# A transformer layer on one core: affinities in four column quarters, and moved messages, loads, tables and residuals

## The chip, the cores and the metric

The kernel runs on one core of one Trainium2 chip. The metric is device time in microseconds (us) of one execution; the median of three runs of the kernel before stands below, beside one profiled execution.

## What is computed

The input `x` is 4 x 1024 tokens of 256 values. The layer adds causal attention with 16 heads of 16 values and a distance penalty for each head, then a mixture of 8 experts, of which each token takes one:

```python
x = x + attention(layernorm(x), q_w, k_w, v_w, o_w)      # softmax(q k / 4 - slope * distance, causal) v, then o_w
y = layernorm(x)
aff = y @ centroids.T                                    # 4096 x 8
eid = argmax(aff); alpha = sigmoid(sum(y * centroids[eid]))
xln = layernorm(y) * ln_g[eid] + ln_b[eid]
out = x + y + alpha * (relu(xln @ w1[eid] + b1[eid]) @ w2[eid] + b2[eid])
```

## The kernel before

The order of the work on each engine is written out by hand; the engines meet in counting semaphores. There are four stages.

**Projections** (to about 112 us). Eight chunks of 512 tokens, `chunk(b, f)`: VectorE (DVE) normalises the next chunk (L1048), TensorE (PE) turns it (`turn`, L1315), ScalarE (ACT) copies it, PE makes q and k (L1381) and v (L1398). Each q and k is split into three bf16 parts, which SyncE (SP) stores to DRAM (L583). SP also loads the next chunk's tokens (`load_x`, L541) and, from the stored parts, one group's operands (`load_group`, 13 loads, L568 to L573). At the start PE waits for the identity, the three weights and four small tables (L1345), turns the tables into `tabT` and waits for ScalarE's copy of them.

**Maxima of group 0** (to about 131 us): PE makes scores and VectorE takes row maxima of them.

**Sixteen groups** `group(n)` of four heads, each in 12 steps s. In each step PE makes this group's scores for the exponential (`exp_scores`, L1422), four score chunks of the next group for the maxima (`score_chunk`, L1369), and the values of the step two before (`values`, L1441: weights of 32 columns, so that four heads stand on the four column quarters of the array). VectorE takes the chunks' maxima (L1070, L1073), ScalarE the exponentials (L959), GpSimd (POOL) the causal mask (L773). PSUM has eight banks: 0 to 3 for the exponentials, 6 for the values, and the ring 7, 4, 5 for all other jobs. `ring_jobs` lists these in the order in which PE makes them, and `ring_free` lets each wait until the job three places earlier in the list has been read: a chunk by VectorE's maximum, a "proj" by VectorE's residual, a "list" by VectorE's sum, an "out", "yt" or "aff" by a ScalarE copy.

Between these stand the steps of finished chunks of 512 tokens, in pairs of groups: an even group n turns the attention (steps 7, 9) and projects the first half of its message (step 11); the odd group after it projects the second half (step 1), adds the residuals (`residual`, VectorE, L1126, after the first maximum of steps 0 and 2), normalises on GpSimd, turns y (`turn_y`, steps 9 and 10, copies of ScalarE in steps 10 and 11) and makes the affinities (step 11, `affinity`, L1501: tokens as 128 x 128 weights, 8 columns of centroids moving); the next even group picks the experts; the odd one after it fills the token lists (step 5) and adds them (`add_list`, VectorE, L1172, after the second maximum of step 6). Groups 5, 7, 9, 11 and 13 are the odd ones with a message that still have a next group's chunks beside them; 7, 9, 11 and 13 add a list too.

**Tail and experts** (from about 676 us). The last two chunks' messages, affinities, ranks and lists are made in a chain, GpSimd gathers tokens by expert (L836), and 39 tiles of 128 tokens go through the expert's two products (`up`, L1666; `down`, L1684). `up` waits until the expert's number of `w_ready` is reached. SP gives these in one loop (L658 to L660), after it has waited for the third gather and issued the loads of experts 5 to 7.

Of the kernel before, what the change touches and what calls it, by code (L numbers as in the profile page):

```python
# [21 lines left out]
P = 128  # L22
# [69 lines left out]
def ring_jobs():  # L92

    yield "maxima", 0, 0
    for n in range(NG):
        one, two, three, four = (chunk_in(n, stage) for stage in range(4))
        is_last = n == NG - 1
        for s in range(NS):
# [19 lines left out]
            if s in (9, 10) and two is not None:  # L118
                yield "yt", two, s - 9
# [18 lines left out]
    yield "yt", CH - 2, 1  # L138
    yield "aff", CH - 2, 0
    yield "yt", CH - 1, 0  # L140
    yield "yt", CH - 1, 1
    yield "aff", CH - 1, 0
# [53 lines left out]
def layer_kernel(nc, x, wq, wk, wv, wo, cent, ln_g, ln_b, w1, b1, w2, b2,  # L196
# [9 lines left out]
    with ctx:  # L206
# [18 lines left out]
        tabT = sb("tabT", [P, TABS], F32)  # L225
        b2r = sb("b2r", [P, E * D], F32)
# [104 lines left out]
        weights_in = sem("weights_in")  # L331
        CONSTS = 13
# [53 lines left out]
        yt_ready, yt_sb = sem("yt_ready"), sem("yt_sb")  # L386
        aff_ready, aff_sb = sem("aff_ready"), sem("aff_sb")
# [150 lines left out]
        def _(sp):  # L538
# [5 lines left out]
            sp.dma_start(identF[:, :], ident).then_inc(weights_in, 16)  # L544
# [30 lines left out]
            def chunk(b, f, last):  # L575

                if not (isinstance(b, int) and b == B - 1):
                    sp.wait_ge(xn_s, 2 * b + f + 1)
                    load_x(b + 1, f)
                for i in range(4):  # L580
                    sp.wait_ge(part3_s, 8 * b + 4 * f + i + 1)
                    dst = qk_dram[i // 2, :, bass.ds(b * D + (i % 2) * P, P), f * HALF:(f + 1) * HALF]
                    sp.dma_start(dst.rearrange("a p t -> p a t"),  # L583
                                 parts[:, f, i].rearrange("p (a t) -> p a t", a=3)).then_inc(parts_out[f], 16)
                if isinstance(b, int) and (b, f) == (0, 1):
# [4 lines left out]
            chunks_of(sp, chunk)  # L590
# [61 lines left out]
            sp.sem_inc(packed_done, 1)  # L652
            sp.wait_ge(gat_in[UNROLL - 1], 16)
# [3 lines left out]
            for e in range(E):  # L657
# [7 lines left out]
        def _(pool):  # L665
# [5 lines left out]
            pool.memset(onesB[:, :], 1.0)  # L671
            for e in range(E):
# [186 lines left out]
        def _(act):  # L859
# [8 lines left out]
            act.wait_ge(tab_ready, 1)  # L868
            act.copy(tabT[:, :], ps[:, 6, 0:TABS]).then_inc(tab_sb, 1)  # L869

# [19 lines left out]
            chunks_of(act, chunk)  # L890

# [29 lines left out]

            def copy_aff(j):
                act.wait_ge(aff_ready, j + 1)
                after(act, pick_s, j - 1)
                act.copy(affs[:, j % 2].rearrange("p t e -> p (t e)"),
                         ps[:, RING_BANK["aff", j, 0], 0:TC * E]).then_inc(aff_sb, 1)
# [6 lines left out]
            def group(n, u):  # L933
                one, two, three = (chunk_in(n, stage) for stage in range(3))
                for s in range(NS):
# [11 lines left out]
                    if s in (10, 11) and two is not None:  # L947
                        copy_yt(two, s - 10)
# [85 lines left out]
        def _(dve):  # L1034
# [45 lines left out]
            def step_maxima(n, s, between=None):  # L1080
# [35 lines left out]
            dve.wait_ge(fill, 1)  # L1116
            for f in range(2):
# [56 lines left out]
            def group(n, u):  # L1174
                two, three, four = (chunk_in(n, stage) for stage in range(1, 4))
                for s in range(NS):
                    def between(h):
# [4 lines left out]
                        if two is not None:  # L1182
                            if s in (0, 2) and h == 0:
# [5 lines left out]
                        if four is not None and s == 6 and h == 1:  # L1189
                            add_list(four)  # L1190
                        if three is not None:
                            if s == 1:
# [6 lines left out]
                    else:  # L1199
                        for h in range(HG):  # L1200
# [112 lines left out]
        def _(pe):  # L1313
# [4 lines left out]
            pe.wait_ge(weights_in, 16 * 8)  # L1318
# [10 lines left out]
            transpose(ps[:, 6, 0:TABS], tabs[0:TABS, :], TABS).then_inc(tab_ready, 1)  # L1329
            pe.wait_ge(tab_sb, 1)  # L1330
# [3 lines left out]
            def ring_free(*job):  # L1334
# [17 lines left out]
                elif kind == "yt":  # L1352
                    pe.wait_ge(yt_sb, 2 * n + at + 1)
                elif kind == "aff":
# [408 lines left out]
```

## Time and profile before

| | before |
|---|---|
| median of 3 runs (lowest, highest) | 1057.79 us (1057.52, 1058.68) |
| the profiled execution, its span | 1057.02 us, 1055.2 us |
| PE busy | 965.0 us, 91% of the span |
| weight loads of PE (PEld) | 517.9 us, 49% |
| DVE busy | 674.4 us, 64% |
| ACT busy | 468.3 us, 44% |
| POOL busy | 447.6 us, 42% |
| mean granted clock of TensorE | 0.958 of 2.4 GHz |

A busy PE is not PE at its peak, since matmuls are pipelined and their ends are modelled: what PE lost is read from its waits, and what an instruction costs in a stream from the distance between starts. A wait is put down to whoever released it last.

### The profile page before, as it was taken

To read this page: it belongs to the slowest core of one execution; us is meant where nothing else is said; L and a number is where in the kernel's file an instruction comes from. 1 tells how busy PE (TensorE), PEld (TensorE's weight loads), DVE (VectorE), ACT (ScalarE), POOL (GpSimd) and SP (SyncE) were. 2 spreads that over 40 slices of the span, in tenths; PEclk is the share of its full clock that TensorE was granted. 3 is DMA by queue.
4 is the path that set the end of the run, shared out by engine and by line. 5 is a ranking of instruction groups with operands and counts; after the bars stand their busy time and mean duration, and the time that the engine had idled before them with its cause. 6 is when DMAs were issued, how large, how long until landed. Compare 5 with 4: busy or idle time off the path is not lost. (4 is left out here: it accounts for less than half of the span.)

```text
span 1055.2 us, 18246 instructions
## 1 busy us (share of the span) xinstructions
PE 965.0 (91%) x5473; PEld 517.9 (49%) x5474; DVE 674.4 (64%) x2124; ACT 468.3 (44%) x861; POOL 447.6 (42%) x754
## 2 busy tenths in 40 slices
PE   5989899999999899899899999853999999999996
PEld 3555333333434343434344344542667667667664
DVE  4576988888887777777777874271444444444442
ACT  2433166666666457566656666430222222222221
POOL 4444223333266574676656667721222222222231
PEclk9999689999999998999999999955999999999999
DMA  6764655433456417407524517747111111111100
GB/s 215 158 227 150 121 62 63 62 44 57 46 63 95 69 22 120 63 7 120 62 48 78 61 47 234 217 124 257 47 50 45 36 53 41 44 52 32 40 20 4
DMA packets 68011, 88.52 MB, mean 84 GB/s; under 512 B 9900, under 2 KB 52255, under 8 KB 67747
## 3 DMA queue, kind: packets, MB, share of 16 engines
q1 hardware_dynamic: 62948, 75.04, 35.1%
q0 software_dynamic: 4992, 12.61, 3.9%
q8 instruction: 36, 0.59, 0.3%
q14 instruction: 35, 0.28, 0.1%
HBM read 63.88 MB, written 26.10 MB: 85 GB/s over the span
## 5 line engine op out<-in xcount | busy, mean ns | idle before, releaser
L959 ACT ACTIVATE arena<-ps 128x1024 f32<-128x1024 f32 (+3 forms) x384 | 295.6, 813 | 133.8 <-PE ps L1422 132.5
L1070 DVE CUSTOM_DVE_ANT_0 ps<-ps,maskF 128x512 f32<-128x512 f32 (+3 forms) x512 | 242.1, 512 | 75.3 <-PE ps L1369 71.5
L1369 PE MATMUL ps<-arena 99*128 99x512 bf16 (+3 forms) x768 | 236.2, 343 | 30.5 <-DVE mx L1070 9.3
L1422 PE MATMUL ps<-arena 102*128 102x512 bf16 (+3 forms) x768 | 193.2, 333 | 0.9 <-DVE mx L1070 0.7
L1369 PEld LDWEIGHTS ps<-arena 99*128 99x128 bf16 x768 | 74.2, 98 | 227.9 <-DVE mx L1070 88.6
L1073 DVE TENSOR_REDUCE mx<-ps 128x1 f32<-128x512 f32 x256 | 164.4, 685 | 29.7 <-PE ps L1369 28.2
L1441 PE MATMUL ps<-arena 128*32 128x512 f32 (+3 forms) x1536 | 164.5, 500 | 0.0
L773 POOL TENSOR_SCALAR_AFFINE_SELECT arena<-arena 128x512 f32<-128x512 f32 x128 | 81.7, 639 | 173.6 <-ACT arena L959 172.6
L1666 PE MATMUL ps<-arena 128*128 x312 | 142.4, 600 | 10.6 <-SPq L659 10.2
L1684 PE MATMUL ps<-arena 128*128 x624 | 147.3, 379 | 1.0 <-ACT arena L1023 1.0
L836 POOL DMA_INDIRECT arena<-packed_tokens,ids x39 | 40.3, 1033 | 239.4 <-DVE arena L1303 224.8
L1684 PEld LDWEIGHTS ps<-arena 128*128 128x128 f32 x624 | 115.6, 190 | 31.6 <-issue 19.4
L1023 ACT ACTIVATE arena<-ps,tabT 128x128 f32<-128x128 f32 x156 | 44.7, 368 | 191.8 <-PE ps L1315 191.8
L1315 PE MATMUL ps<-identF,arena 128*128 128x128 f32 x710 | 104.9, 278 | 26.2 <-DMA tabs<-in_L_ffn_centroids_dram 10.9
L1315 PEld LDWEIGHTS ps<-identF,arena 128*128 128x128 f32 x710 | 86.6, 143 | 45.8 <-issue 12.3
L1666 PEld LDWEIGHTS ps<-arena 128*128 128x128 f32 x312 | 57.0, 193 | 68.3 <-issue 68.3
L1422 PEld LDWEIGHTS ps<-arena 102*128 102x128 bf16 x768 | 70.4, 100 | 37.7 <-ACT arena L959 6.7
L1279 DVE COPY arena<-ps 128x512 f32<-128x512 f32 x39 | 26.9, 691 | 77.5 <-PE ps L1666 77.5
L1070 DVE DVE_READ_ACCUMULATOR2_ANT mx<- 128x1 f32 x512 | 72.1, 141 | 0.0
L1272 DVE TENSOR_SCALAR arena<-ps,tabT 128x128 f32<-128x128 f32 x78 | 28.4, 406 | 62.0 <-PE ps L1315 61.8
L1381 PE MATMUL ps<-arena 128*128 128x512 f32 x128 | 58.8, 605 | 0.6 <-ACT tabT L869 0.6
L1441 PEld LDWEIGHTS ps<-arena 128*32 128x32 f32 x1536 | 30.3, 108 | 57.1 <-issue 39.9
(150 smaller groups left out, 932.7 us busy)
## 6 DMA issues: line engine op xcount, KB each, us to landing
arena<-qk_parts SPq DMA_DIRECT2D x192, 128.0 KB
arena<-in_L_ffn_w_dram SPq DMA_DIRECT2D x16, 1024.0 KB, 11.7
qk_parts<-arena SPq DMA_DIRECT2D x32, 384.0 KB, 2.5
packed_tokens<-arena SPq DMA_DIRECT2D x8, 1026.0 KB, 8.6
arena<-in_L_attn_x_dram SPq DMA_DIRECT2D x16, 512.0 KB, 5.2
arena<-mrows SPq DMA_DIRECT2D x96, 4.0 KB, 1.7
b2r<-in_L_ffn_b_dram SPq DMA_DIRECT2D x1, 1024.0 KB
arena<-packed_tokens,ids POOLq DMA_INDIRECT x39, 3.4
```

The costliest lines, as they stand in the source:

```text
L773: pool.affine_select(out=block_cols, in_=block_cols, pattern=[[0, HG], [1, P]], compare_op=ALU.is_ge, fill=0.0, base=0, channel_multiplier ...
L959: act.activation(probs[s % 3][:, 2 * p:2 * p + 2, c:], ps[:, 2 * p:2 * p + 2, c:], ACT.Exp).then_inc(exp_s, 1)
L1023: last = act.activation(hT[:, c], ps[:, 3, c * P:(c + 1) * P], ACT.Relu, bias=tabT[:, bass.ds(e * FC + c, 1)])
L1070: dve.tensor_tensor_reduce(src, src, maskF[:, HALF - w:], 1.0, LOW, ALU.add, ALU.max, dst).then_inc(max_s, 1)
L1073: dve.tensor_reduce(dst, src, AX, ALU.max).then_inc(max_s, 1)
L1315: return pe.transpose(dst, src, identF[0:rows, 0:rows])
L1369: pe.matmul(ps[:, score_bank(n, s, h), 0:chunk_cols(s)], q_aug[u][0:KS, t // 4, h, (t % 4) * P:(t % 4 + 1) * P], k_aug[u][0:KS, h, c * HAL ...
L1381: mm = pe.matmul(ps[:, 2 + i, :], wqkv[:, i // 2, c, m:m + P], xnT[:, f, c], start=(c == 0), stop=(c == DC - 1))
L1422: mm = pe.matmul(ps[:, h, c:], k_aug[u][0:KE, h, kt * P:(kt + 1) * P], q_aug[u][0:KE, half, h, c:], start=True, stop=not (s in DIAG and st ...
L1441: mm = pe.matmul(ps[32 * h:32 * h + 32, 6, c:], v_grp[u][:, kt, h, :], probs[s % 3][:, h, c:], start=(kt == 0), stop=(s in (3, NS - 1)))
L1666: mm = pe.matmul(ps[:, 1 + half, :], eT[:, u, c], w_cols[:, bass.ds(e * EACH + (c * F + half * HALF), HALF)], start=(c == 0), stop=(c == D ...
L1684: mm = pe.matmul(ps[:, 5 + u, 0:D], hT[:, c], w_cols[:, bass.ds(e * EACH + (DC * F + c * D), D)], start=(c == 0), stop=(c == FC - 1))
```

## The change

On SyncE, `load_x(2, 0)` goes ahead of `load_group(0, 0)`, and the loop over chunks is written out. The identity, the three weights and the tables get a semaphore each, and PE turns the tables after the last chunk. Messages of experts 0 to 4 (`w_ready`) are given before the wait for the third gather. On VectorE the residuals stand ahead of the first maximum of steps 0 and 2, and the list's sum ahead of the first of step 6 (`between(-1)`). y is turned one step earlier (steps 8, 9; copies in 9, 10). The affinities take the centroids, padded to 32 columns (`centP`), as weights and 128 tokens as columns: four 128-token blocks go to the four column quarters of one bank in step 10 (a new ring job, "affT"), ScalarE copies the bank in step 11, PE turns it once (job "aff").

```diff
-            if s in (9, 10) and two is not None:
-                yield "yt", two, s - 9
+            if s in (8, 9) and two is not None:
+                yield "yt", two, s - 8
+            if s == 10 and two is not None:
+                yield "affT", two, 0
...
-            sp.dma_start(identF[:, :], ident).then_inc(weights_in, 16)
+            sp.dma_start(identF[:, :], ident).then_inc(ident_in, 16)
...
-                sp.dma_start(tabs[at:at + rows.shape[0], :], rows).then_inc(weights_in, 16)
+                sp.dma_start(tabs[at:at + rows.shape[0], :], rows).then_inc(tabs_in, 16)
...
+                if (b, f) == (1, 0):
                     for g in range(2):
                         sp.wait_ge(parts_out[g], 64)
                     load_group(0, 0)
...
             sp.sem_inc(packed_done, 1)
+            for e in range(5):
+                sp.wait_ge(w_in[e], 32)
+                sp.sem_inc(w_ready, 1)
             sp.wait_ge(gat_in[UNROLL - 1], 16)
             sp.wait_ge(yt_ready, 2 * CH)
             for e in range(5, E):
                 load_weights(e)
-            for e in range(E):
+            for e in range(5, E):
...
+            def copy_afft(j):
+                act.wait_ge(afft_ready, j + 1)
+                act.copy(affT[:, :], ps[:, RING_BANK["affT", j, 0], 0:P]).then_inc(afft_sb, 1)
...
+                    if s in (9, 10) and two is not None:
+                        copy_yt(two, s - 9)
+                    if s == 11 and two is not None:
+                        copy_afft(two)
...
                 copy_yt(j, 1)
+                copy_afft(j)
                 if j == CH - 1:
                     pack_norm(CH - 2)
                 copy_aff(j)
...
+                if between is not None:
+                    between(-1)
                 for h in range(HG):
                     maximum(n, s, h)
...
-                            if s in (0, 2) and h == 0:
+                            if s in (0, 2) and h == -1:
                                 residual(two, s // 2)
...
-                        if four is not None and s == 6 and h == 1:
+                        if four is not None and s == 6 and h == -1:
                             add_list(four)
...
-            pe.wait_ge(weights_in, 16 * 8)
+            pe.wait_ge(ident_in, 16)
...
             turn(1, 0)
-            transpose(ps[:, 6, 0:TABS], tabs[0:TABS, :], TABS).then_inc(tab_ready, 1)
-            pe.wait_ge(tab_sb, 1)
+            pe.wait_ge(weights_in, 16 * 3)
...
             pe.wait_ge(v_sb, 2 * CH)
+            pe.wait_ge(tabs_in, 16 * 4)
+            transpose(ps[:, 6, 0:TABS], tabs[0:TABS, :], TABS).then_inc(tab_ready, 1)
...
             def affinity(j):
+
                 pe.wait_ge(yt_sb, 2 * j + 2)
+                pe.wait_ge(cent_s, 1)
+                ring_free("affT", j, 0)
+                bank = RING_BANK["affT", j, 0]
+                for c in range(DC):
+                    for t in range(TC):
+                        mm = pe.matmul(ps[32 * t:32 * t + 32, bank, 0:P], centP[:, c, :], yT[:, c, t * P:(t + 1) * P],
+                                       start=(c == 0), stop=(c == DC - 1))
+                mm.then_inc(afft_ready, 1)
+
+            def turn_affinity(j):
+                pe.wait_ge(afft_sb, j + 1)
                 ring_free("aff", j, 0)
...
+                transpose(ps[:, RING_BANK["aff", j, 0], 0:P], affT[:, :]).then_inc(aff_ready, 1)
```

How the rows move, on three engines (line numbers of the kernel before, then of the changed one). SyncE, end of the first group's load; `arena<-qk_parts` are rows of that load, `arena<-in_L_attn_x_dram` is `load_x(2, 0)`. Before:

```order
L571 DMA arena<-qk_parts 16x4x1024
L573 DMA arena<-in_alibi_dram 3x4096
L436 UNCONDITIONAL_BRANCH
L436 ISA
L541 ISA [waits xn_s]
L541 DMA arena<-in_L_attn_x_dram 128x4x256
```

In the changed kernel, the start of the same load:

```order
L596 DMA qk_parts<-arena 128x3x512 [waits part3_s] x4
L550 DMA arena<-in_L_attn_x_dram 128x4x256 [waits xn_s]
L577 DMA arena<-qk_parts 16x8x512 [waits parts_out1,parts_out0]
L580 DMA arena<-qk_parts 16x4x1024
L577 DMA arena<-qk_parts 16x8x512
```

The load of tokens moved from behind the group's 13 loads to ahead of them and of their wait. VectorE, first step of an odd group (`mx` are maxima, the 128x512 tensor_tensor is the residual), before:

```order
L1092 TENSOR_TENSOR mx<-mx 128x16
L1070 ISA ps,mx<-ps,maskF 128x512
L1070 ISA mx 128x1
L1126 TENSOR_TENSOR arena<-ps,arena 128x512
L1070 ISA ps,mx<-ps,maskF 128x512
```

In the changed kernel:

```order
L1115 TENSOR_TENSOR mx<-mx 128x16
L1153 TENSOR_TENSOR arena<-ps,arena 128x512
L1091 ISA ps,mx<-ps,maskF 128x512
L1091 ISA mx 128x1
L1091 ISA ps,mx<-ps,maskF 128x512
```

The residual changed places with the first maximum. PE, steps 8 to 11 of group 5 (128x128 with `identF` are transposes, 128x512 and 128x128 of `arena` alone are chunks or exponentials' scores), the end of step 10 and step 11 before:

```order
L1315 MATMUL ps<-identF,arena 128x128 x4
L1422 MATMUL ps<-arena 128x128 x2
L1369 MATMUL ps<-arena 128x128 x2
L1422 MATMUL ps<-arena 128x128 x2
L1369 MATMUL ps<-arena 128x128
L1441 MATMUL ps<-arena 32x384 x4
L1369 MATMUL ps<-arena 128x128
L1501 MATMUL ps<-tabT,arena 128x8 x8
```

In the changed kernel the same, from the end of step 10:

```order
L1530 MATMUL ps<-arena,centP 32x128 x8
L1450 MATMUL ps<-arena 128x128 x2
L1397 MATMUL ps<-arena 128x128 x2
L1450 MATMUL ps<-arena 128x128 x2
L1397 MATMUL ps<-arena 128x128
L1469 MATMUL ps<-arena 32x384 x4
L1397 MATMUL ps<-arena 128x128
L1342 MATMUL ps<-identF,affT 128x128
```

The affinities moved from the end of step 11 to the end of step 10, in the place of the second four transposes of y, and one transpose stands where they were.

## Rows read from the trace of the kernel before

**Rows 1.** Waits of PE, 0 to 130 us: us in total, times, longest
```profile
PE ps L1315 <- DMA tabs<-in_L_ffn_centroids_dram: 10.9, 1, 10.9
```

**Rows 2.** Timeline, 0 to 40 us: start us, us, what, idle before
```profile
8.18 1.38 DVE L1048 TENSOR_SCALAR arena<-arena,mv,rstd 128x256 f32<-128x256 f32 x4 [1.50 <-POOL rstd L683]
...
13.74 8.60 PE L1381 MATMUL ps<-arena 128*128 128x512 f32 x16 [0.64 <-ACT tabT L869]
```

**Rows 3.** Timeline, 31 to 78 us: the stores, load_x(2, 0), and PE's chunks
```profile
31.46 5.52 SPq L583 DMA_DIRECT2D qk_parts<-arena  x4
...
48.81 0.42 SPq L541 DMA_DIRECT2D arena<-in_L_attn_x_dram  x1
48.89 7.03 PE L1381 MATMUL ps<-arena 128*128 128x512 f32 x16
...
55.52 1.41 DVE L1038 BATCH_NORM_STATS2 st<-arena 128x6 f32<-128x256 f32 x4 [8.96 <-DMA arena<-in_L_attn_x_dram]
...
66.54 7.03 PE L1381 MATMUL ps<-arena 128*128 128x512 f32 x16
...
77.74 7.03 PE L1381 MATMUL ps<-arena 128*128 128x512 f32 x16
```

**Rows 4.** Waits of PE, 130 to 710 us
```profile
PE ps L1369 <- DVE arena L1126: 8.7, 10, 0.9
...
PE ps L1369 <- DVE lists L1172: 4.3, 4, 1.1
```

**Rows 5.** Timeline of PE and DVE, group 9, end of group 8 and step 0
```profile
427.57 1.95 PE L1480 MATMUL ps<-wos,arena 128*128 128x256 f32 x8
...
430.93 0.69 DVE L1126 TENSOR_TENSOR arena<-ps,arena 128x512 f32<-128x512 f32 x1
```

**Rows 6.** Timeline of PE: affinities of group 9, then values of group 10
```profile
466.09 1.90 PE L1501 MATMUL ps<-tabT,arena 128*128 128x8 f32 x16
467.85 0.59 PE L1422 MATMUL ps<-arena 102*128 102x512 bf16 x2
...
472.21 0.42 PE L1441 MATMUL ps<-arena 128*32 128x128 f32 x8
472.57 0.28 PE L1369 MATMUL ps<-arena 99*128 99x256 bf16 x1
```

**Rows 7.** Timeline, group 9, end of step 8 and start of step 9
```profile
457.81 0.60 PE L1315 MATMUL ps<-identF,arena 128*128 128x128 f32 x4
...
458.25 0.49 PE L1422 MATMUL ps<-arena 102*128 102x384 bf16 x2
458.45 0.39 ACT L910 COPY turned<-ps 128x272 f32<-128x272 f32 x1 [0.90 <-PE ps L1315]
```

**Rows 8.** Stretches: from:to, us, busy us by engine, granted clock, DMA; then PE's timeline
```profile
392.25:402.40 10.15, 10.15 (x47) 4.27 (x46) 5.59 (x24) 5.30 (x8) 4.55 (x9) 0.50 0.09 18
...
539.00:542.30 3.30, 3.30 (x12) 1.07 (x14) 1.68 (x5) 1.91 (x3) 0.64 (x3) 0.50 0.01 2
...
392.79 0.59 PE L1422 MATMUL ps<-arena 102*128 102x512 bf16 x1
...
403.78 0.22 PE L1422 MATMUL ps<-arena 102*128 102x128 bf16 x1
...
474.89 0.28 PE L1422 MATMUL ps<-arena 102*128 102x128 bf16 x2
```

**Rows 9.** Timeline of ACT in the tail
```profile
693.02 0.59 ACT L920 COPY arena<-ps 128x512 f32<-128x512 f32 x1 [0.27 <-PE ps L1315]
...
693.51 1.70 ACT L983 ACTIVATE arena<-arena,small 128x256 f32<-128x256 f32 x4
...
697.28 0.19 ACT L925 COPY affs<-ps 128x32 f32<-128x32 f32 x1 [2.07 <-PE ps L1501]
```

**Rows 10.** Timeline of DVE and PE where the experts start
```profile
719.89 0.73 DVE L1272 TENSOR_SCALAR arena<-ps,tabT 128x128 f32<-128x128 f32 x2 [5.86 <-PE ps L1315]
...
729.79 2.92 PE L1666 MATMUL ps<-arena 128*128 x3 [10.22 <-SPq L659]
```

More of the change, by code:

```diff
@@ L138, in ring_jobs @@
     yield "yt", CH - 2, 1
+    yield "affT", CH - 2, 0
     yield "aff", CH - 2, 0
@@ L225, in layer_kernel @@
         tabT = sb("tabT", [P, TABS], F32)
+        centP = sb("centP", [P, DC, 32], F32)
+        affT = sb("affT", [P, P], F32)
         b2r = sb("b2r", [P, E * D], F32)
@@ L573, in load_group, with chunk @@
                 sp.dma_start(k_aug[u][96:99], alibi[bass.ds(n * 3, 3)]).then_inc(aug_in[u], 16)
-            def chunk(b, f, last):
-                if not (isinstance(b, int) and b == B - 1):
+            def chunk(b, f):
+                if b < B - 1:
                     sp.wait_ge(xn_s, 2 * b + f + 1)
                     load_x(b + 1, f)
[L580 to L585, printed above, removed]
+                if (b, f) == (1, 0):
                     for g in range(2):
@@ L588, in chunk @@
                     load_group(0, 0)
-            chunks_of(sp, chunk)
+                for i in range(4):
+                    sp.wait_ge(part3_s, 8 * b + 4 * f + i + 1)
+                    dst = qk_dram[i // 2, :, b * D + (i % 2) * P:b * D + (i % 2 + 1) * P, f * HALF:(f + 1) * HALF]
+                    sp.dma_start(dst.rearrange("a p t -> p a t"),
+                                 parts[:, f, i].rearrange("p (a t) -> p a t", a=3)).then_inc(parts_out[f], 16)
+            for b in range(B):
+                for f in range(2):
+                    chunk(b, f)
             load_group(1, 1)
@@ L671, in _ @@
             pool.memset(onesB[:, :], 1.0)
+            pool.memset(centP[:, :, :], 0.0)
             for e in range(E):
@@ L890, in _ @@
             chunks_of(act, chunk)
+            act.wait_ge(tab_ready, 1)
+            act.copy(tabT[:, :], ps[:, 6, 0:TABS]).then_inc(tab_sb, 1)
             def copy_mt(n, half):
@@ L924, in copy_aff @@
                 after(act, pick_s, j - 1)
-                act.copy(affs[:, j % 2].rearrange("p t e -> p (t e)"),
-                         ps[:, RING_BANK["aff", j, 0], 0:TC * E]).then_inc(aff_sb, 1)
+                act.copy(affs[:, j % 2], ps[:, RING_BANK["aff", j, 0], 0:P].rearrange("p (t c) -> p t c", t=TC)[:, :, 0:E]
+                         ).then_inc(aff_sb, 1)
             def copy_rank(j):
@@ L1116, in _ @@
             dve.wait_ge(fill, 1)
+            dve.wait_ge(tab_sb, 1)
+            cent_at = E * (FC + 2 * DC)
+            centT = tabT[:, cent_at:cent_at + E * DC].rearrange("p (e c) -> p c e", c=DC)
+            dve.tensor_copy(centP[:, :, 0:E], centT).then_inc(cent_s, 1)
             for f in range(2):
@@ L1199, in group @@
                     else:
-                        for h in range(HG):
+                        for h in range(-1, HG):
                             between(h)
@@ L1353, in ring_free @@
                     pe.wait_ge(yt_sb, 2 * n + at + 1)
+                elif kind == "affT":
+                    pe.wait_ge(afft_sb, n + 1)
                 elif kind == "aff":
@@ L1604, in group @@
                         turn_output(n, 0)
-                    if s in (9, 10) and two is not None:
-                        turn_y(two, s - 9)
+                    if s in (8, 9) and two is not None:
+                        turn_y(two, s - 8)
+                    if s == 10 and two is not None:
+                        affinity(two)
                     if s == 10 and is_last:
@@ L1612, in group @@
                         if two is not None:
-                            affinity(two)
+                            turn_affinity(two)
                         if is_last:
```

21 lines of the change are left out of this document (8 added, 13 removed).

## The prediction

> **What bounds the kernel now.** I read the waits of PE first, stage by stage, and then the timeline around each wait. PE is the engine that almost everything waits for, so what it lost waiting is what a change of order can give back. The reader is to see five losses. At the start PE stands until the last table lands, at 10.9 us [rows 1], though the first normalised tokens are ready at 9.56 (8.18 + 1.38) [rows 2]. In the projections one chunk takes 17.65 us from start to start (48.89 to 66.54), where the next takes 11.20 (66.54 to 77.74): VectorE sat idle for 8.96 us, because its tokens came late [rows 3]. In the groups PE waits 8.7 us for residuals, in 10 pieces, and 4.3 us for list sums, in 4 [rows 4]. At the end of groups 7 and 11 the granted clock fell to 0.50, that is to 1.2 GHz, and stayed there for 10.15 and 3.30 us [rows 8]. And where the experts start PE waits 10.22 us for SyncE, though VectorE had the first tile scaled at 720.62 [rows 10].
>
> **The change, part by part.** Negative is faster; all against the profiled execution of 1057.02 us, whose span is 1055.2 and which lies 0.77 us under the median.
>
> *Start.* PE turns at 9.6 instead of 10.9, and the copy of the tables no longer stands ahead of the first product at 13.74 [rows 1, 2]: -1.4. The bounds are -1.3 (the turn alone) and -1.5. The tables' transpose now stands before the maxima of group 0, which VectorE paces; it delays them by between 0 and the 0.44 us that four transposes take (457.81 to 458.25) [rows 7]: +0.2. VectorE's small copy of the centroids and GpSimd's fill of `centP` fall where these engines wait for others, so they cost nothing; without that cover each would be a few tenths.
>
> *Load of tokens.* The load was issued at 48.81 and VectorE had it at 55.52, 6.7 us later; now it follows the four stores that end at 36.98 (31.46 + 5.52) [rows 3]. Even with 6.7 us it is there before 46.56, when VectorE became free for it (55.52 - 8.96). The chunk takes 11.20 us like its neighbours: -6.5. What is late next is the load after it, which still stands behind the group's 13 loads. It has the place of a transfer that was in front of it, and a chunk more of time, so I put 0 on it; the bounds of the whole term are -6.5 and 0.
>
> *Residuals and lists.* In group 9 the first half of the message is made by 429.5 (427.57 + 1.95), but VectorE takes it only at 430.93, after a maximum that itself waits for PE [rows 5]. Put first, the residual runs in VectorE's idle time and is done about 0.7 us after 429.5, before PE asks for the bank. The same holds in step 2 and for the list in step 6. All of 8.7 and 4.3 us goes [rows 4]; the modelled ends hide a little more of each of the 14 waits, some 0.1 us by the starts, so I take -8.9 and -4.6, and bound them at -15 and at -9 together (a third stays, as VectorE now reaches the maxima of that step later).
>
> *Affinities in the groups.* They take 1.76 us of PE (466.09 to 467.85) [rows 6]. The nearest row to the new ones is a set of values on four quarters with 128 columns in f32: 0.36 us to the next product (472.21 to 472.57) [rows 6]. Two such sets are 0.72 us, and the one transpose a quarter of 0.44, 0.11 [rows 7]: -0.93 in each of five groups, -4.6. Against that stands a new wait. ScalarE copies the turned output at 458.45, 0.64 us after its four transposes began [rows 7]. Now four transposes of y follow these at once, and ScalarE takes y's copy, of 0.59 us [rows 9], ahead of the output's: y ends at 458.69, its copy runs from about 458.9 to 459.5, the output's 0.39 us to 459.9. The second chunk of step 9, which needs the output's bank, could start at about 459.25; the exponentials and chunks behind it on PE stand 0.6 us, and VectorE's maxima with them: +3.1 over five groups. Net -1.5; the bounds are -4.6 (no such wait) and +2 (it is a microsecond each).
>
> A rule of the Trainium skill bears on the quarters: "TensorEngine Tiling (Array Packing)", section "Tiling Modes", says that changing the tiling mode, not just the tile, drains the engine. The rows above hold that change already, since the 0.36 us run to a full-width product. Should each of the affinities' changes cost a whole product more, 0.36 us at either end, the sum would be 3.6 us higher over five groups, by an estimate from that rule.
>
> *The clock.* Both falls came right after the affinities, in which 1.76 us hold 16 instructions of 8 columns [rows 6, 8]; with sets of quarters in their place I expect them gone. Group 8 needed 10.99 us from its start to step 3 (392.79 to 403.78), group 10 only 7.04 (467.85 to 474.89) [rows 6, 8]: 3.95 us lost in 10.15 us at 1.2 GHz, 0.39 for each. With 3.30 us at the second fall that is 3.95 + 1.3: -5.2. The bounds are -5.2 and 0.
>
> *Tail.* The last affinities are shorter, but ScalarE's order is now y's copy, the quarters' copy, the four packing steps of 1.70 us, then the affinities' copy. From 693.61 the quarters take some 1.4 us on a slow clock (twice 0.72), their copy 0.4, the packing 1.70: 697.1, against 697.28 now [rows 9]. The packing was hidden behind PE and no longer is: -0.1. The bounds are -1.5 and +1.
>
> *Experts.* The first product needs the scaled tile, at 720.62, and the message of expert 0, which SyncE now gives before the gathers land. PE starts at 720.7 instead of 729.79 [rows 10]: -9.1. The last experts' weights then still arrive under the first tiles, as no one needs them; the fourth tile's gather meets their end, for which I bound the term at -7.
>
> The sum is -1.4 + 0.2 - 6.5 - 8.9 - 4.6 - 1.5 - 5.2 - 0.1 - 9.1 = -37.1: 1019.9 for the profiled execution, 1020.7 against the median, so **1021 us**.
>
> **The rivals.**
> 1. *The lower clock stays*, or comes elsewhere in the groups. For it: the falls hit only two of five such groups, so more than the affinities may decide, and the change puts a new PE wait in step 9. Against: other groups, with waits of 0.9 us, did not fall. 1021 + 5 = 1026.
> 2. *The new wait at ScalarE is not there*, as VectorE or ScalarE hide it, and the waits taken away were longer than their records: 1021 - 3 - 2 = 1016.
> 3. *The load does not come earlier for VectorE*: the group's loads hold it up, or the next load takes its place as the late one. For it: the load took 6.7 us in the crowd. Against: it is issued 11.8 us earlier. 1021 + 6.5 = 1027.5.
> 4. *The quarters do not run side by side, or PE drains at each change between quarters and full products.* I price that at two more lengths of 0.36 us [rows 6] in each of five groups, 3.6 us, and some tenths in the tail: 1025. The rows on values speak against it. This is the rule of the Trainium skill named above, "Tiling Modes", taken at its dearest.
> 5. *Slower than before, by the clock.* Place: odd groups, steps 8 to 11, where PE's work gets thinner and waits for ScalarE. Price: 0.39 us for each us at 1.2 GHz. It decides from 95 us on (37 / 0.39), half of what five odd groups last, if each takes the 38.4 us of group 9 (429.5 to 467.85) [rows 5, 6]; all of them would give 1021 + 75 = 1096. For it: the clock fell there twice. Against: never for longer than 10.15 us.
>
> **How the numbers follow.** Forecast 0.60, rivals 0.15, 0.12, 0.05, 0.05 and 0.03. The range reaches from the second rival with the residuals' bound, 1014, to the first with the quarters' price and a late gather, 1021 + 5.2 + 3.6 + 2, some 1032. The measurement can tell about 0.2%, 2.1 us, from no change. All cases but the fifth lie over 20 us below it: faster 0.96; several misses together could end near none, 0.01; slower 0.03.
>
> **What would show it.** Right: the first turn at 9.6 us; all chunks of the projections 11.2 us apart after the first; no waits of a chunk on the residual or the list; no stretch at 0.50 between 140 and 650 us; a new wait of a chunk on the output's copy in step 9 of the odd groups, about 0.6 us each; the affinities at 0.7 us; the tail as long as now; and the first product of the experts 0.1 us after the scaled tile. Wrong: a chunk of 17 us, a clock at 0.50 in the groups, or a wait of the first tile on something new, such as a gather or GpSimd.

## The result, and the profile after

The changed kernel takes 1018.88 us (median of 4 runs, 1018.22 to 1020.40) against 1058.17 (median of 4 runs, 1057.52 to 1058.68): 0.963 of the time before, with an interval of 0.961 to 0.965. Its profiled execution took 1018.83 us, with a span of 1017.0, 38.2 us under the span of before. The span falls into these stretches:

| from ... to | before | after | difference |
|---|---|---|---|
| start ... second chunk of the projections | 26.50 | 25.67 | -0.83 |
| ... group 0 | 105.00 | 98.67 | -6.33 |
| ... group 15 | 512.40 | 489.94 | -22.46 |
| ... first tile scaled | 76.71 | 77.35 | +0.64 |
| ... first product of the experts | 9.18 | 0.15 | -9.03 |
| ... end | 325.39 | 325.23 | -0.16 |

**Start and load.** PE, SyncE and VectorE in the timeline of the changed kernel, 0 to 68 us (start us, us, what, idle before):

```profile
9.66 1.94 PE L1342 MATMUL ps<-identF,arena 128*128 128x128 f32 x8 [9.66 <-DVE arena L1069]
12.37 9.13 PE L1409 MATMUL ps<-arena 128*128 128x512 f32 x16 [0.77 <-ACT arena L880]
...
36.19 0.69 SPq L550 DMA_DIRECT2D arena<-in_L_attn_x_dram  x1
...
45.63 1.40 DVE L1059 BATCH_NORM_STATS2 st<-arena 128x6 f32<-128x256 f32 x4
...
48.06 7.03 PE L1409 MATMUL ps<-arena 128*128 128x512 f32 x16
...
59.75 1.41 DVE L1059 BATCH_NORM_STATS2 st<-arena 128x6 f32<-128x256 f32 x4 [2.84 <-DMA arena<-in_L_attn_x_dram]
```

Against [rows 1 to 3]: the first turn now waits for VectorE alone, at 9.66, and the load of tokens is issued at 36.19 instead of 48.81. VectorE takes it at 45.63 without having been idle, and PE's chunks stand 11.2 us apart (48.06, 59.26, 70.45). The next load is late now: VectorE waits 2.84 us for it, inside the room that it has, and PE does not feel that. Before, PE's side of the long chunk was a wait of 4.55 us:

```profile
60.48 1.42 PE L1315 MATMUL ps<-identF,arena 128*128 128x128 f32 x8 [4.55 <-DVE arena L1048]
```

Just behind it the granted clock fell to 0.50, from 61.10 to 64.51 us, with PE busy at 1.2 GHz. The four kernels of this study with the old order of loads all show such a fall, of 3.4 or 6.8 us, in this wait of 4.4 to 6.5 us or within 1.0 us behind it; the ten with the new order show none there.

**Groups.** All waits of PE from 140 to 650 us in the changed kernel (us in total, times, longest):

```profile
PE ps L1397 <- DVE mx L1091: 9.3, 30, 0.4
PE ps L1397 <- DVE mx L1094: 3.9, 10, 0.4
PE ps L1342 <- POOL arena L780: 2.5, 2, 1.5
PE ps L1397 <- ACT turned L924: 2.1, 5, 0.4
PE ps L1441 <- POOL mparts L734: 1.3, 6, 0.3
```

The 8.7 us for residuals and 4.3 us for list sums of [rows 4] are gone. New is the wait for ScalarE's copy of the turned output, five times, and the wait for GpSimd's parts of the maxima (`mparts`) is 1.3 us in six pieces, where it was 0.3 us in one. The two waits for L780 are not new: the kernel before has them behind 650 us. The same stretch of time in both kernels (from:to, us, busy us of PE, PEld, DVE, ACT and POOL, granted clock, share and GB/s of DMA), the kernel before first; the changed one is further on in its work by 650 us, so the busy times do not compare, but the clock does:

```profile
140.00:650.00 510.00, 481.64 (x3401) 202.58 (x3397) 406.19 (x1305) 318.66 (x481) 278.51 (x534) 0.99 0.45 66
```

```profile
140.00:650.00 510.00, 488.58 (x3565) 203.79 (x3563) 407.41 (x1307) 334.81 (x513) 299.05 (x561) 1.00 0.48 79
```

Between 140 and 650 us the clock stays at 2.4 GHz in the changed kernel; no stretch like those of [rows 8] is left there. Where the step lengths went, by the starts of the first scores of each step (us), in groups that no fall of the clock touches:

| step of an odd group | before | after |
|---|---|---|
| 0, 1, 2 | 3.70, 3.61, 3.25 | 2.67, 3.85, 2.46 |
| 6, with a list | 4.34 | 3.10 |
| 8, 9, 10, 11 | 3.27, 3.06, 2.93, 3.61 | 3.71, 3.66, 3.16, 1.58 |

The other steps of the odd groups are the same. In the even groups behind them step 0 is 0.30 us longer and step 1 0.28 shorter, so that these groups keep their length. Group 9 of the changed kernel, steps 8 to 11, PE and ScalarE (ACT):

```profile
437.45 1.04 PE L1342 MATMUL ps<-identF,arena 128*128 128x128 f32 x8
...
438.52 0.59 ACT L934 COPY arena<-ps 128x512 f32<-128x512 f32 x1 [1.34 <-PE ps L1342]
...
439.01 0.39 ACT L924 COPY turned<-ps 128x272 f32<-128x272 f32 x1
...
439.45 0.39 PE L1397 MATMUL ps<-arena 99*128 99x512 bf16 x1 [0.42 <-ACT turned L924]
...
441.32 0.39 PE L1397 MATMUL ps<-arena 99*128 99x512 bf16 x1
...
441.54 0.60 PE L1342 MATMUL ps<-identF,arena 128*128 128x128 f32 x4
...
444.25 0.39 PE L1397 MATMUL ps<-arena 99*128 99x512 bf16 x1
...
444.57 0.64 PE L1530 MATMUL ps<-arena,centP 128*32 128x128 f32 x16
...
445.14 0.28 PE L1450 MATMUL ps<-arena 102*128 102x128 bf16 x2
445.26 0.39 PE L1397 MATMUL ps<-arena 99*128 99x128 bf16 x2
...
446.61 0.28 PE L1342 MATMUL ps<-identF,affT 128*128 128x128 f32 x1
446.72 0.60 PE L1450 MATMUL ps<-arena 102*128 102x512 bf16 x2
```

The eight transposes at 437.45 are the output's four and then y's. ScalarE copies y first, then the output, and the second chunk of step 9 stands 0.42 us for it. The affinities take 0.57 us (444.57 to 445.14) and their turn 0.11 (446.61 to 446.72), where [rows 6] had 1.76. The chunks of step 11 follow at 445.26 without a wait; in the kernel before the second of them stood for a maximum, ahead of the affinities:

```profile
464.75 0.23 PE L1369 MATMUL ps<-arena 99*128 99x128 bf16 x1 [0.18 <-DVE mx L1073]
```

**Tail and experts** of the changed kernel:

```profile
645.65 0.51 SPq L616 DMA_DIRECT2D arena<-in_L_attn_x_dram  x1
...
656.54 1.29 DVE L1153 TENSOR_TENSOR arena<-ps,arena 128x512 f32<-128x512 f32 x2 [4.34 <-DMA arena<-in_L_attn_x_dram]
...
666.69 1.71 ACT L1003 ACTIVATE arena<-arena,small 128x256 f32<-128x256 f32 x4
666.85 0.47 PE L1342 MATMUL ps<-identF,affT 128*128 128x128 f32 x1 [0.39 <-ACT affT L938]
668.30 0.17 ACT L943 COPY affs<-ps 128x32 f32<-128x32 f32 x1
...
670.55 4.22 SPq L623 DMA_DIRECT2D packed_tokens<-arena  x2
...
684.76 0.20 DVE L1286 TENSOR_SCALAR ids<-ps 128x39 int32<-128x39 f32 x1 [1.18 <-PE ps L1594]
685.97 1.31 POOL L851 DMA_INDIRECT arena<-packed_tokens,ids  x1 [13.95 <-issue]
...
691.77 5.64 PE L1705 MATMUL ps<-arena 128*128 x8 [1.19 <-DVE arena L1299]
```

PE's 10.22 us of [rows 10] are 1.19, and only 0.15 of these lie behind the scaled tile. VectorE waits 4.34 us for the last tokens, whose load takes 10.9 us from its issue. And the packing (L1003) does stand between the affinities' turn, done at 667.32, and their copy at 668.30.

### The profile page after: what moved, and what is told of

The parts are those of the page before. It is cut to its first block, busy times and chain, and to the rows that moved or that the text cites. A ratio compares the mean times of both kernels' runs of the same rounds, so it can differ in the third digit from the quotient of the medians.

```text
span 1017.0 us, 18208 instructions
## 1 busy us (share of the span) xinstructions
PE 946.5 (93%) x5481; PEld 503.0 (49%) x5482; DVE 674.2 (66%) x2125; ACT 469.3 (46%) x869; POOL 447.3 (44%) x755
## 4 chain that ended last, share of the span: by engine, by line
PE 81%; DVE 12%; DMA 2%; issue 2%; ACT 1%; POOL 1%; DVEq 0%; POOLq 0%; ACTq 0%; SPq 0%
PE ps L1705 13%; PE ps L1723 13%; PE ps L1469 13%; PE ps L1397 12%; PE ps L1450 10%; PE ps L1342 8%; PE ps L1409 6%; DVE ps L1091 5%; PE ps L1426 3%; DVE mx L1094 3%; PE ps L1510 2%; DMA arena<-in_L_attn_x_dram 1%; DVE st L1159 1%; DVE arena L1153 1%; DVE mx L1091 1%
## 5 line engine op out<-in xcount | busy, mean ns | idle before, releaser
L1397 PE MATMUL ps<-arena 99*128 99x512 bf16 (+3 forms) x768 | 234.0, 340 | 19.4 <-DVE mx L1091 10.4
L1450 PE MATMUL ps<-arena 102*128 102x512 bf16 (+3 forms) x768 | 190.3, 329 | 0.9 <-DVE mx L1091 0.7
```

What stands on the lines that cost most here:

```text
L1397: pe.matmul(ps[:, score_bank(n, s, h), 0:chunk_cols(s)], q_aug[u][0:KS, t // 4, h, (t % 4) * P:(t % 4 + 1) * P], k_aug[u][0:KS, h, c * HAL ...
L1450: mm = pe.matmul(ps[:, h, c:], k_aug[u][0:KE, h, kt * P:(kt + 1) * P], q_aug[u][0:KE, half, h, c:], start=True, stop=not (s in DIAG and st ...
```

## Experiments

Each is compared with the kernel before on its own chip. A stage is read from one profiled execution of each.

**One part alone.** Four kernels make one part of the change in the kernel before.

`b_messages`, the early messages:

```diff
             sp.sem_inc(packed_done, 1)
+            for e in range(5):
+                sp.wait_ge(w_in[e], 32)
+                sp.sem_inc(w_ready, 1)
...
-            for e in range(E):
+            for e in range(5, E):
```

> The kernel before with the early messages alone. Theory: the 9.1 us of the experts' start is a wait for a message and nothing else, so this part alone gives 9.0 to 9.2 us, about 1049, and the first product starts 0.1 to 0.2 us after its scaled tile. Rival: the weights of experts 5 to 7, whose loads fall under the first tiles, or the fourth tile's gather take part of it back: under 7 us, 1051 or more.

Measured 1048.89 us (4 runs), 0.990 of 1059.12, interval 0.988 to 0.993. The first product came 0.15 us after its scaled tile instead of 9.18, and the stretch from there to the end took 326.1 us, 0.7 more than before. The wait was for a message; the loads that still run under the first tiles take back at most those 0.7 us. By the medians this kernel is 10.2 us shorter, 1.1 more than the wait: its one fall of the clock in the groups cost 2.5 us, where before's two cost 5.4, so such differences of a microsecond or more are no part of the edit.

`b_load`, SyncE's order of loads:

```diff
                     load_x(b + 1, f)
...
-                if isinstance(b, int) and (b, f) == (0, 1):
+                if (b, f) == (1, 0):
                     for g in range(2):
                         sp.wait_ge(parts_out[g], 64)
                     load_group(0, 0)
-
-            chunks_of(sp, chunk)
+                for i in range(4):
...
+            for b in range(B):
+                for f in range(2):
+                    chunk(b, f)
```

> The kernel before with the order of SyncE's loads alone. Theory: one late load of tokens cost 6.45 us; the chunk that took 17.65 us takes 11.2, group 0 starts 6.4 to 6.5 us earlier, and the time is about 1051.7. Rival: the gain is lost before group 0 ends, as the first maxima wait for the group's load, which now comes later: 1054 or more.

Measured 1052.23 us, 0.993 (0.990 to 0.995), 6.9 us less by the medians. All chunks stood 11.2 us apart after the second, and group 0 began at 124.76 instead of 131.50. So nothing was lost before group 0's end. The falls of the clock came after groups 9 and 13 in this execution.

`b_first`, residuals and list sums ahead of the maxima:

```diff
+                if between is not None:
+                    between(-1)
                 for h in range(HG):
                     maximum(n, s, h)
...
-                            if s in (0, 2) and h == 0:
+                            if s in (0, 2) and h == -1:
                                 residual(two, s // 2)
...
-                        if four is not None and s == 6 and h == 1:
+                        if four is not None and s == 6 and h == -1:
                             add_list(four)
...
```

> The kernel before with the residuals and list sums ahead of the maxima, and nothing else. Theory: steps 0, 2 and 6 of the odd groups get shorter by 1.03, 0.79 and 1.24 us and step 1 longer by 0.24, 12.9 us over five groups and four lists, and the falls of the clock after groups 7 and 11 stay, since the affinities are the old ones: about 1045. Rival: the falls came from PE's waits for residuals as well, and go with them: 1039.5, with no stretch at 0.50 between 140 and 650 us.

Measured 1041.83 us, 0.983 (0.981 to 0.986). The four steps had the lengths of the changed kernel to 0.02 us. One fall was left, of 3.41 us, after group 5, so this kernel is near neither of the two times: its groups took 495.14 us, 17.3 less than before, of which 12.9 is these steps and most of the rest is that the execution had fewer falls. PE no longer waits for a residual or a list here, so the fall that is left did not need these waits.

`b_quarters`, the affinities and the turns of y:

```diff
-            if s in (9, 10) and two is not None:
-                yield "yt", two, s - 9
+            if s in (8, 9) and two is not None:
+                yield "yt", two, s - 8
+            if s == 10 and two is not None:
+                yield "affT", two, 0
...
```

> The kernel before with the affinities on four column quarters, the turns of y one step earlier, and nothing else. Theory: steps 8 to 11 of the odd groups get shorter by 0.76 us, 3.8 us over five groups, and the falls of the clock after groups 7 and 11 go, 5.5 us, while the tail gives 0 to 0.7: 9.3 to 10, about 1048. Rival: the falls stay, and the gain is 4 us: about 1054.

Measured 1047.91 us, 0.990 (0.987 to 0.992). Steps 8 to 11 were 3.71, 3.66, 3.16 and 1.58 as in the changed kernel, and the clock did not fall in the groups, which took 502.95 us, 9.5 less than before.

**The clock.** `a_old_aff` is the changed kernel with the affinities of before, that is with the piece above undone:

```diff
-            if s in (8, 9) and two is not None:
-                yield "yt", two, s - 8
-            if s == 10 and two is not None:
-                yield "affT", two, 0
+            if s in (9, 10) and two is not None:
+                yield "yt", two, s - 9
...
```

> The changed kernel with the affinities of before (8 columns moving, y turned in steps 9 and 10). Theory: the falls of the clock come after these affinities, in whichever odd group, and not after waits for residuals or messages: at least one stretch at 0.50 between 140 and 650 us right after a step 11, 1.3 to 5.5 us, and steps 8 to 11 longer by 0.76 in each of five groups: 1023.5 to 1028. Rival: with the waits for residuals and lists gone there is no fall, and only the 3.8 us come back: 1022.5.

Measured 1024.48 us (1023.04 to 1025.48), 5.6 over the changed kernel. The steps 8 to 11 were 3.27, 3.06, 2.93 and 3.61 again, but the profiled execution, the shortest of the four, shows no fall. That is the rival's picture in this execution; the other three, 1.4 to 2.4 us longer, have no trace. Over all profiled executions of this study: five kernels have the old affinities at the end of step 11, with five such groups each, and the clock fell at the end of step 11, between 0.6 us ahead of it and 0.3 us behind, in 6 of these 25 groups (before: 7 and 11; `b_messages`: 9; `b_load`: 9 and 13; `b_first`: 5; here none). The eight executions with quarters have none in 40 groups, five of them in `b_quarters`, where PE still waits for residuals and lists. One fall in `b_messages`, PE's timeline:

```profile
462.55 2.01 PE L1504 MATMUL ps<-tabT,arena 128*128 128x8 f32 x16
464.41 1.01 PE L1425 MATMUL ps<-arena 102*128 102x512 bf16 x2
```

and the stretches of two falls in `b_load` (columns as above):

```profile
457.00:460.40 3.40, 3.40 (x13) 1.06 (x16) 1.63 (x5) 1.86 (x3) 0.77 (x4) 0.50 0.00 0
600.40:614.00 13.60, 13.52 (x63) 4.97 (x67) 7.86 (x34) 6.66 (x11) 5.87 (x12) 0.50 0.13 39
```

PE was busy through the affinities and through the fall, so no wait of PE stands directly ahead of it; the short waits for maxima in step 11 (0.2 us) stand ahead of all 25, fallen or not. Two scores of 512 columns took 1.01 us instead of 0.60 behind it. Group 10 of `b_messages` and group 14 of `b_load` were 2.4 and 5.0 us longer than without a fall.

`a_old_shape` keeps the new place, at the end of step 10, and takes the old shape, so that the turn in step 11 goes too:

```diff
-                for c in range(DC):
-                    for t in range(TC):
-                        mm = pe.matmul(ps[32 * t:32 * t + 32, bank, 0:P], centP[:, c, :], yT[:, c, t * P:(t + 1) * P],
+                for t in range(TC):
+                    for c in range(DC):
+                        mm = pe.matmul(ps[:, bank, t * E:(t + 1) * E], yT[:, c, t * P:(t + 1) * P], centP[:, c, 0:E],
...
```

> The changed kernel with the affinities in their new place (end of step 10) but in the shape of before: 16 products with the tokens as weights and 8 columns moving, copied in step 11, no turn. Theory: the place and the shape pay apart. PE takes 1.76 us for them instead of 0.57 and saves the turn of 0.11, so steps 8 to 11 are 1.08 us longer in each of five groups, 13.2 instead of 12.1, and the groups 5.4 us longer, 495.3, with falls of the clock on top where they come. Rival: step 11 has more waiting for maxima than the 0.38 us that the quarters hid, and hides part of the longer products too: under 0.6 us for each group.

Measured 1025.84 us (1023.73 to 1026.45). PE's timeline of it in group 9:

```profile
447.24 1.85 PE L1522 MATMUL ps<-centP,arena 128*128 128x8 f32 x16
448.94 0.27 PE L1442 MATMUL ps<-arena 102*128 102x128 bf16 x2
```

The affinities took 1.70 us there. Steps 8 to 11 were 3.71, 3.66, 4.20 and 1.43, 13.00 in sum: 0.89 over the quarters' 12.11, not 1.08, and the groups took 494.61 us, 4.7 longer. The shape is worth most of a microsecond for each group, as the theory has it, with a little more hidden than I thought. The rest of the 7.0 us lies outside the groups: by the profiled executions, 7.5 us apart, 0.7 ahead of group 0, 1.0 up to the first scaled tile, where two more affinities of the old shape stand, and 1.1 behind it. No fall came in its five groups, too few to say whether shape or place keeps the clock up.

**The new wait.** `a_turned_first` puts ScalarE's copy of the turned output ahead of the copy of y:

```diff
-                    if s in (9, 10) and two is not None:
-                        copy_yt(two, s - 9)
...
                     if s == OUT_AT[0]:
                         copy_turned(n, 0)
+                    if s in (9, 10) and two is not None:
+                        copy_yt(two, s - 9)
```

> The changed kernel with ScalarE's copy of the turned output ahead of its copy of y in step 9. Theory: the wait that the change put into step 9 costs nothing, since PE gets it back in step 11, which is 0.4 to 0.5 us shorter than with no wait ahead of it: step 9 shorter, step 11 longer, the sixteen groups within 0.5 us of the changed kernel's. Rival, as predicted: the wait costs 0.6 us in each of five groups, and the groups get 2 to 3 us shorter, 1016.

Measured 1015.77 us (1014.19 to 1016.59), 0.960 of before. Group 9 of it, where the chunk no longer waits:

```profile
437.96 0.39 ACT L924 COPY turned<-ps 128x272 f32<-128x272 f32 x1 [0.90 <-PE ps L1342]
...
438.40 0.59 ACT L934 COPY arena<-ps 128x512 f32<-128x512 f32 x1
438.52 0.59 PE L1397 MATMUL ps<-arena 99*128 99x512 bf16 x2
```

Step 9 was 3.06 us instead of 3.66 and step 11 stayed at 1.58; the groups took 487.14 us, 2.8 less. My theory fell: nothing is given back, and the wait costs 0.60 us in each of five groups, as the prediction had it.

**The tail.** `a_pack_behind` moves the packing behind the copies:

```diff
-                if j == CH - 1:
-                    pack_norm(CH - 2)
                 copy_aff(j)
             copy_rank(CH - 2)
-            pack_sum(CH - 2)
+            pack_norm(CH - 2)
             copy_rank(CH - 1)
+            pack_sum(CH - 2)
```

> The changed kernel with the packing of the chunk before last behind the copies of the last affinities and of its ranks, and the copy of the last ranks ahead of its sums. Theory: the last affinities are turned at 667.32 and copied only at 668.30, behind the packing; the whole chain behind them moves by 0.9 us, 1018. Rival: the last packed store, which ended 1.2 us before the token lists, is late next, and under 0.4 us is left.

Measured 1021.03 us (1020.53 to 1021.45), 2.2 more than the changed kernel:

```profile
672.60 3.93 SPq L623 DMA_DIRECT2D packed_tokens<-arena  x2
...
684.78 0.20 DVE L1285 TENSOR_SCALAR ids<-ps 128x39 int32<-128x39 f32 x1 [1.19 <-PE ps L1593]
688.34 1.31 POOL L851 DMA_INDIRECT arena<-packed_tokens,ids  x1 [14.27 <-SPq L663]
```

Counted from the landing of the last tokens (657.30 here, 656.54 in the changed kernel), the ids came 0.74 us earlier. But the last packed store was issued 1.0 us later, took 11.2 us instead of 9.3, and GpSimd now waits 2.4 us for it. The rival's mechanism, at a higher price than it had: two chains end within 1.2 us here, and what shortens one at the cost of the other loses. Not all of the 2.2 us are the edit's: the stretch from group 15 to the first scaled tile is 78.48 us, 1.1 over the changed kernel's 77.35, and 0.8 came ahead of the second chunk, which the edit does not touch. `a_same`, `a_no_start` and `a_turned_first` have the changed kernel's tail as it is and took 76.25 to 76.66 there, so the edit costs between 1.1 and 2.2 us.

`a_rows_alone` puts the last load of tokens first:

```diff
-            store_packed(CH - 3)
             load_rows(CH - 1)
+            store_packed(CH - 3)
             sp.wait_ge(st_ready, 24 * NG)
+            sp.wait_ge(xr_in[1], 16 * (CH // 2))
             load_weights(4)
```

> The changed kernel with the load of the last chunk's tokens ahead of the packed store, and expert 4's weights behind its landing. Theory: this load took 10.9 us because store and weights shared the engines of the DMA, and VectorE waited 4.3 us for it; now it lands before PE's last message at 653.8, and VectorE goes on at 653.9 instead of 656.54: 2.6 us, 1016.3. Rival: the store alone keeps the load slow, or the later store or weights hold up the packing or the first experts: under 0.5 us, or slower.

Measured 1016.13 us (1015.05 to 1018.03), 2.75 less than the changed kernel. Its tail:

```profile
644.86 0.37 SPq L616 DMA_DIRECT2D arena<-in_L_attn_x_dram  x1
645.33 0.45 SPq L623 DMA_DIRECT2D packed_tokens<-arena  x1
...
651.96 0.69 DVE L1154 TENSOR_TENSOR arena<-ps,arena 128x512 f32<-128x512 f32 x1
653.68 0.69 DVE L1154 TENSOR_TENSOR arena<-ps,arena 128x512 f32<-128x512 f32 x1 [1.03 <-PE ps L1511]
```

The load landed 4.2 us after its issue, the last residual waits for PE and no longer for tokens, and the stretch from group 15 to the first scaled tile is 74.31 us instead of 77.35, or of the 76.25 to 76.66 in the three other executions of the old order. With a store of 1 MB ahead of it and 2 MB of weights behind it this load of 0.5 MB had taken 10.9 us; which of the two held it up more was not tried apart. The Trainium skill, "DMA: Bandwidth & Descriptors", section "Issuing engines are not separate DMA queues", says that transfers run on the same 16 DMA engines and interleave, whichever engine started them. SyncE started all of these, and the two landings agree with the interleaving.

**The start, a repetition and the sum.** `a_same` is the changed kernel again. `a_no_start` takes back the start:

```diff
-            pe.wait_ge(ident_in, 16)
+            pe.wait_ge(weights_in, 16 * 8)
...
             turn(1, 0)
-            pe.wait_ge(weights_in, 16 * 3)
+            transpose(ps[:, 6, 0:TABS], tabs[0:TABS, :], TABS).then_inc(tab_ready, 1)
+            pe.wait_ge(tab_sb, 1)
```

`a_both` has the edits of `a_turned_first` and `a_rows_alone` together (both diffs stand above).

> The changed kernel again, as the neighbour of the next three on one chip. Theory: 1017.5 to 1020.5, the groups 489.8 to 490.3 us, no stretch at 0.50 between 140 and 650 us. Rival: a fall of the clock shows here too, so that its absence so far was chance: the groups 491.5 us or more.

> The changed kernel with the start of before: one semaphore for the identity, weights and tables, and the tables turned ahead of the first product. Theory: the clock rises between 16.0 and 18.8 us whenever PE began, so of the 0.4 to 1.3 us by which the first product comes later about half is left at the second chunk, and the time is 0.4 us over the changed kernel's, within what the runs can tell. Rival: the whole 1.2 us stays: 1020.

> The changed kernel with two edits together: the copy of the turned output ahead of the copy of y, and the last load of tokens ahead of the packed store with expert 4's weights behind its landing. Theory: they lie in different stages and add up, 3.0 in the groups and 3.0 in the tail: 6 us under the changed kernel beside it, about 1012.9. Rival: the packed store, which the second edit leaves 1 us ahead of the ids, or the weights take part of it: under 5 us.

Measured on one chip: `a_same` 1019.50 us (5 runs, 1019.15 to 1019.91), its groups 490.20 us with no fall; `a_no_start` 1019.86 (1019.72 to 1021.23); `a_both` **1014.12** (1012.40 to 1014.62), 0.958 of before (0.955 to 0.960).

`a_no_start` began its first product at 13.26 us and `a_same` at 12.33, but the second chunk came at 26.28 and 26.21: the clock rose at 16.75 in the one and at 17.57 in the other. Over all profiled executions it rose between 15.97 and 18.84, and the first product came at 13.25 on average with the old start (6 kernels) and at 12.47 with the new (8), the second chunk at 26.43 and 26.13. So 0.3 us is left of 0.8.

`a_both` is 5.4 us under `a_same` by the medians, 3.0 of it in the groups (487.22 us), 2.0 up to the first scaled tile (74.23 us against 76.25), and the rest behind it. That lies between the theory's 6 and the rival's less than 5. It beats both kernels.

## Why the prediction came out, point by point

1021 was forecast and 1018.88 measured, inside 1014 to 1032. By the terms of its sum:

| term | forecast | measured | read from |
|---|---|---|---|
| start and tables' turn | -1.2 | -0.7 | second chunk -0.83, then +0.12 to group 0 |
| load of tokens | -6.5 | -6.45 | chunks 17.65 and 11.20 us apart |
| residuals | -8.9 | -7.9 | 5 x (-1.03 + 0.24 - 0.79) |
| lists | -4.6 | -5.0 | 4 x -1.24 |
| affinities in the groups | -1.5 | -3.8 | 5 x -0.76, steps 8 to 11 |
| the clock | -5.2 | -5.4 | groups 7, 8 and 12, steps without a fall |
| tail | -0.1 | +0.6 | group 15 to the scaled tile |
| experts | -9.1 | -9.0 | wait after the scaled tile |

With -0.35 for one longer step of group 2 of before and -0.2 in the experts these make the 38.2 us of the spans.

- *Load, lists, experts*: mechanism and size held; `b_load` and `b_messages` show the first and the last alone, `b_first` the lists beside the residuals. Rival 3 did not come, and the fourth tile's gather took nothing back that can be seen. What I had not seen in the load's 6.45 us is the clock: 4.55 were PE's wait, and the other 1.9 lie in the turn and v's products behind it, which took 6.06 us instead of 4.17 with 3.4 us of them at 1.2 GHz.
- *Residuals*: the mechanism held; the size was 1.0 too large, since step 1 is 0.24 us longer than before.
- *Start*: the term was mis-sized. I took the first product's shift for the gain and left out that PE then works longer at 1.2 GHz: from 12.37 to 16.45, where it was 13.74 to 16.72. That gives 0.55 of the 1.37 back, and before's profiled execution had its tables late (first turn at 10.94, at 10.19 to 10.46 in the other five kernels with that start).
- *Affinities*: this step missed. I set the products' 0.93 us against the new wait's 0.6. The wait was right (`a_turned_first`), and the products were near (1.76 to 0.57 and 0.11, 1.08 less). What I left out is where they stand: step 11 up to the affinities took 1.85 us before (3.61 - 1.76), and takes 1.47 now (445.14 to 446.61), because with the products ahead of it in step 10 VectorE's maxima are done when PE asks. The sum is -1.08 - 0.38 + 0.60, and 0.10 by which step 10 grew beyond the products (3.16 - 0.57, against 2.49 in the even groups that have neither): -0.76. `a_old_shape` has the same shorter step 11 with the old products.
- *The rule on tiling modes*: its dearest reading, rival 4, did not come. In the trace the 16 products start in four sets of four, 0.11 us apart: 0.44 of the 0.57 us is this stream, and 0.13 are left for the edges. A further 0.10 stand ahead of the first product, where a chunk of 512 columns takes 0.32 us to the next start (444.25 to 444.57) instead of 0.22 with a transpose behind it (441.32 to 441.54): the 0.10 by which step 10 grew. My "the rows above hold that change already" was half right: the 0.36 us of [rows 6] hold the way back to full products and not the way in. Both edges together cost 0.23 us, where rival 4 had 0.72. The Trainium skill, "TensorEngine Tiling (Array Packing)", section "Tiling Modes", has PE drain where the mode changes. These edges, of some 0.1 us each, agree with it.
- *The clock*: that the term's size was right is luck of this one execution: the other four kernels with the old affinities lost 6.5 (`b_load`), 2.5 (`b_messages`), 1.3 (`b_first`) and 0 us (`a_old_aff`) to falls in the groups. That the old affinities bring the falls is supported by 6 in 25 against none in 40; that it is their 8 columns and not their place was not settled. Rivals 1 and 5 had no part.
- *Tail*: small, and its sign is not shown. In this pair the chain behind the last tokens is 0.7 us shorter (35.80 to 35.09), but the tokens' load was issued 0.4 us later after group 15's start and took 10.9 us instead of 9.9. The other executions put that down to spread: with the changed kernel's tail as it is, the stretch is 76.25 to 77.35 us in four, and 76.46 to 77.99 in four with the tail of before; the load took 9.9 to 10.9 us in the former and 9.7 to 10.4 in the latter. The term left out what that load shares (`a_rows_alone`).

Rival 2, which came nearest in time (1016), was wrong in its reason: the new wait is there. The forecast was 2.1 us too high. By the spans the sum was 1.1 us short: the affinities' miss of 2.3 outweighed the residuals (1.0), the tail (0.7) and the start (0.5) on the other side, so that the total came this near is in part luck. Most of the other microsecond is that before's profiled execution lay 0.77 us under its median, while the changed kernel's lies at its own.

## What to carry to other kernels

An instruction that two engines wait on belongs ahead of work that itself waits for one of them; such swaps gave 13 of 38 us here, the 0.24 us by which step 1 grew already taken off. What a product costs depends on where it stands: ahead of step 11's wait for maxima the affinities hide 0.38 us of it in each group, behind it they hid none. And before a wait is removed, look at which copy, load or store now comes second: the two best further edits were an order of two copies on ScalarE and of two transfers on SyncE, and a third that moved work onto the other of two nearly tied chains lost 1 to 2 us.

## What the runs showed of the hardware that I had not expected

- In the groups the granted clock fell with PE busy and waiting for nothing, at the end of 16 products of 8 columns, but only of some of them: which groups it hit differed from kernel to kernel, and stretches of 3.4 to 13.6 us cost 0.37 to 0.40 us for each us. In the projections it fell in or just behind a wait of PE of 4.4 to 6.5 us, in all four kernels that had this wait.
- Starting PE 0.8 us earlier did not bring the clock's rise forward: it came between 15.97 and 18.84 us under either start.
- One load of 0.5 MB took 4.2 us in the two kernels that issue it first and hold the weights back, and 9.7 to 10.9 us in the twelve that issue it behind a store of 1 MB and with weights following.
